# Graph-attention layer: ten row tiles transposed by TensorE instead of eight, xn on GpSimd, squares loaded in smaller pieces

**Profiler page.** How to read it: one execution, slowest core, us unless ns; L and a number is a source line. 1 busy time by engine, 2 the same in 40 slices (tenths; PEclk the granted TensorE clock), 3 DMA queues, 4 the chain that set the end, 5 groups by cost and what they waited for, 6 DMA issues and landing times.

```text
span 717.2 us, 7435 instructions
## 1 busy us (share of the span) xinstructions
PE 633.8 (88%) x2325; PEld 352.1 (49%) x2325; DVE 673.1 (94%) x1392; ACT 531.2 (74%) x422; POOL 182.6 (25%) x206
## 2 busy tenths in 40 slices
PE   4388897999879999799989999799997999979998
PEld 3244443555435554455444554355544554445554
DVE  3699999999989999999998999999999999999995
ACT  4377778678787778867788678876788777786772
POOL 0045311441224420343204441144311442000020
PEclk9699999999989999999998999999999999999999
DMA  8999989999999985999959999799879998967101
GB/s 242 253 283 276 235 245 280 245 228 184 287 287 243 247 269 130 284 223 257 276 174 270 226 220 243 213 253 242 258 149 268 257 231 273 261 157 138 59 1 58
DMA packets 180600, 160.00 MB, mean 223 GB/s; under 512 B 6992, under 2 KB 138192, under 8 KB 179664
## 3 DMA queue, kind: packets, MB, share of 16 engines
q1 hardware_dynamic: 180560, 159.52, 90.3%
HBM read 151.06 MB, written 8.45 MB: 222 GB/s over the span
## 4 chain that ended last, share of the span: by engine, by line
DVE 60%; PE 20%; issue 14%; ACT 3%; SPq 2%; DMA 1%; DVEq 0%; ACTq 0%
DVE block L324 26%; DVE sq_t L333 22%; PE yT_ps L413 14%; PE at_ps L404 4%; DVE xn L341 4%; DVE out_sb L355 2%; DVE part_max L324 2%; ACT block L273 2%; SPq L174 1%; DMA adj_sq<-in_adj_dram 1%; DVE z_inv L338 1%; PE side_ps L419 1%; DVE neg_max L379 1%; DVE f_new L349 1%; ACT block L300 0%
## 5 line engine op out<-in xcount | busy, mean ns | idle before, releaser
L413 PE MATMUL yT_ps<-block,xn 128*128 128x512 f32 x1024 | 494.2, 606 | 28.2 <-ACT yT_sb L280 27.9
L300 ACT ACTIVATE block<-block,neg_max 128x2048 f32<-128x2048 f32 x128 | 256.6, 2005 | 166.9 <-DVE neg_max L379 166.9
L333 DVE STREAM_TRANSPOSE sq_t<-adj_sq 128x1024 f32<-128x1024 f32 x128 | 275.6, 2153 | 9.5 <-DMA adj_sq<-in_adj_dram 9.5
L413 PEld LDWEIGHTS yT_ps<-block,xn 128*128 128x128 f32 x1024 | 181.6, 197 | 159.1 <-issue 156.2
L273 ACT ACTIVATE block<-f_all,f_new 128x2048 f32<-128x2048 f32 x128 | 254.5, 1989 | 1.0 <-DVE f_new L362 1.0
L404 PEld LDWEIGHTS at_ps<-ident,adj_pe 128*128 128x128 f32 x1024 | 158.6, 205 | 165.4 <-DVE part_max L324 83.4
L404 PE MATMUL at_ps<-ident,adj_pe 128*128 128x128 f32 x1024 | 173.0, 294 | 36.4 <-DVE part_max L324 34.9
L324 DVE CUSTOM_DVE_ANT_0 block<-at_ps,block 128x512 f32<-128x512 f32 x256 | 168.8, 707 | 9.0 <-PE at_ps L404 8.9
L324 DVE CUSTOM_DVE_ANT_0 block<-sq_t,block 128x1024 f32<-128x1024 f32 x128 | 158.0, 1234 | 0.0
L238 POOL TENSOR_TENSOR products<-x_in,wa_rows 128x512 f32<-128x512 f32 x56 | 71.9, 1283 | 322.2 <-DVE part_max L324 253.8
L253 POOL TENSOR_TENSOR out_sb<-x_in,bias_sb 128x512 f32<-128x512 f32 x32 | 42.2, 1321 | 180.9 <-DVE part_max L324 142.9
(11 more groups left out here) (23 smaller groups left out, 44.4 us busy)
## 6 DMA issues: line engine op xcount, KB each, us to landing
adj_pe<-in_adj_dram SPq DMA_DIRECT2D x32, 2048.0 KB, 11.7
adj_sq<-in_adj_dram SPq DMA_DIRECT2D x128, 512.0 KB, 12.2
x_in<-in_x_dram SPq DMA_DIRECT2D x8, 1024.0 KB, 5.9
f_all<-f_dram SPq DMA_DIRECT2D x7, 1024.0 KB, 4.9
out_dram<-out_sb SPq DMA_DIRECT2D x7, 1024.0 KB, 10.4
bias_sb<-in_L_gnn_bias_dram SPq DMA_DIRECT2D x1, 1024.0 KB, 10.3
out_dram<-out_sb SPq DMA_DIRECT2D x4, 256.0 KB, 2.0
f_dram<-f_new SPq DMA_DIRECT2D x7, 8.0 KB, 8.1
```

The source lines that it names most:

```text
L300: act.activation(E, E, ACT.Exp, bias=neg_max[:, k % 4:k % 4 + 1], scale=1.0, accum_out=z_sum[:, k % 4:k % 4 + 1]).then_inc(exp_done, 1)
L333: dve.transpose(sq_t[:].rearrange("p (c a) -> p c a", a=SQ), square[:, m]).then_inc(sq_made, 1)
L413: pe.matmul(yT_ps[:, c, :], xn[:, k % (LAG + 1), :], block[:, k % BLOCK_BUFS, cols(c)], start=(n == 0), stop=(n == BLOCKS - 1)).then_inc(m ...
```

**Starting point.**

| | before |
|---|---|
| time, median of 3 runs (lowest to highest) | 719.51 us (719.17 to 720.59) |
| profiled execution: its time; its span | 718.95 us; 717.2 us |
| busy of the span: VectorE (DVE) | 673.1 us (94%) |
| TensorE matmuls (PE) | 633.8 us (88%) |
| ScalarE (ACT); GpSimd (POOL) | 531.2 us (74%); 182.6 us (25%) |
| mean granted TensorE clock | 0.969 |
| moved by DMA; mean rate; share of the 16 engines' span | 160.00 MB; 223 GB/s; 90.3% |
| VectorE waiting for the squares to land (L333) | 9.5 us |
| TensorE waiting for the copy of yT at the turn of a batch (L413) | 27.9 us in 7 waits |
| chain that ended last: DVE; PE; issue; ACT | 60%; 20%; 14%; 3% |

**Computes.**

```python
# x: [8, 2048, 128], adj: [8, 2048, 2048], W: [128, 128], all float32
h = einsum('bnf,fo->bno', x, W)
f1, f2 = h @ a1, h @ a2
e = f1 + swapaxes(f2, 1, 2)              # e[b, i, j] = f1[i] + f2[j]
e = where(e >= 0, e, 0.2 * e)
attention = softmax(adj * e, axis=1)     # over i, the rows of adj
out = einsum('bij,bjo->bio', attention, h) + bias + x
```

**Modification.** Two more row tiles for TensorE, xn on GpSimd, squares in pieces.

TensorE transposes ten row tiles (1280 rows) of each block in three chunks of 512, 512 and 256 columns, each with a PSUM bank of its own, where eight tiles went through three banks in turn. VectorE transposes and multiplies the other 768 rows in place of 1024, and has four `multiply` parts per block in place of three. VectorE keeps the reciprocal; the product that writes `xn` is made by GpSimd, once per block, ahead of that block's `dot` or `add_bias`. TensorE's order alternates one transposed chunk and one multiplied chunk. The squares of a unit come in 24 DMAs of 64 KB, the four quadrants in turn, in place of four of 512 KB.

```diff
--- before.py
+++ after.py
@@ -18,7 +18,7 @@
 UNIT_BUFS = 3
 BLOCK_BUFS = 5
 LAG = 2
-AT_BANKS = 3
+SQ_LOAD = 4
 
 
 def gat_kernel(
@@ -45,12 +45,13 @@
     TOTAL = B * BLOCKS
     ALL_UNITS = B * UNITS
 
-    PE_CHUNKS = CHUNKS // 2
-    PE_ROWS = PE_CHUNKS * CHUNK
-    PE_TILES = PE_ROWS // P
+    PE_TILES = 10
+    PE_ROWS = PE_TILES * P
     PER_CHUNK = CHUNK // P
+    PE_CHUNKS = -(-PE_TILES // PER_CHUNK)
     SQ_ROWS = N - PE_ROWS
     SQUARES = SQ_ROWS // SQ
+    SQ_LOADS = QUADS * SQUARES // SQ_LOAD
     PARTS = PE_CHUNKS + 1
 
 
@@ -103,7 +104,7 @@
         a12 = sb("a12", [P, 2])
 
         yT_ps = psum("yT_ps", [P, CHUNKS, CHUNK])
-        at_ps = psum("at_ps", [P, AT_BANKS, CHUNK])
+        at_ps = psum("at_ps", [P, PE_CHUNKS, CHUNK])
         side_ps = psum("side_ps", [P, CHUNK])
 
         weights_landed = sem("weights_landed")
@@ -143,7 +144,7 @@
 
         code = ctx.enter_context(nc.Block())
 
-        LAST_BANKS = [at_ps[:, i, :] for i in range(AT_BANKS)] + [side_ps[:]]
+        LAST_BANKS = [at_ps[:, i, :] for i in range(PE_CHUNKS)] + [side_ps[:]]
         assert len(LAST_BANKS) == CHUNKS
 
         def wait(eng, s, value):
@@ -170,9 +171,12 @@
                 wait(sp, at_made, PE_CHUNKS * consumed)
                 sp.dma_start(adj_pe[:, slot], adj_by_tile[b, s, :, 0:PE_TILES]).then_inc(pe_landed[slot], 16)
                 wait(sp, sq_made, consumed)
-                for q in (0, 2, 1, 3):
-                    sp.dma_start(adj_sq[quad(q), slot], adj_by_square[b, s, q, :, PE_ROWS // SQ:]
-                                 ).then_inc(sq_landed[slot], 16)
+
+                for c in range(0, SQUARES, SQ_LOAD):
+                    for q in (0, 2, 1, 3):
+                        some = slice(PE_ROWS // SQ + c, PE_ROWS // SQ + c + SQ_LOAD)
+                        sp.dma_start(adj_sq[quad(q), slot, c:c + SQ_LOAD], adj_by_square[b, s, q, :, some]
+                                     ).then_inc(sq_landed[slot], 16)
 
             def load_x(b):
 
@@ -253,14 +257,23 @@
                 pool.tensor_tensor(out_sb[:, rows_of(part), :], x_in[:, b % 2, rows_of(part), :],
                                    bias_sb[:, rows_of(part), :], ALU.add).then_inc(x_added, 1)
 
+            def normalise(k):
+                b, n = k // BLOCKS, k % BLOCKS
+                pool.wait_ge(inv_done, k + 1)
+                wait(pool, mm_done, CHUNKS * (k - LAG))
+                pool.tensor_tensor(xn[:, k % (LAG + 1), :], x_in[:, b % 2, n, :],
+                                   z_inv[:, k % 4:k % 4 + 1].broadcast_to([P, F]), ALU.mult).then_inc(xn_done, 1)
+
+            pool.wait_ge(x_landed[0], 16)
             for k in range(TOTAL):
                 b, n = k // BLOCKS, k % BLOCKS
+                if k > 0:
+                    normalise(k - 1)
                 if n in DOT_STEPS and b + 1 < B:
-                    pool.wait_ge(s_done, PARTS * (k + 1))
                     dot(b + 1, DOT_STEPS.index(n))
                 if n in ADD_STEPS:
-                    pool.wait_ge(s_done, PARTS * (k + 1))
                     add_bias(b, ADD_STEPS.index(n))
+            normalise(TOTAL - 1)
 
         @code.scalar
         def _(act):
@@ -316,7 +329,8 @@
 
                 if part < PE_CHUNKS:
                     dve.wait_ge(at_made, PE_CHUNKS * k + part + 1)
-                    at, where = at_ps[:, (PE_CHUNKS * k + part) % AT_BANKS, :], cols(part)
+                    where = slice(part * CHUNK, min((part + 1) * CHUNK, PE_ROWS))
+                    at = at_ps[:, part, 0:where.stop - where.start]
                 else:
                     dve.wait_ge(sq_made, k + 1)
                     at, where = sq_t[:], slice(PE_ROWS, N)
@@ -328,18 +342,14 @@
                 u, m = k // PER_UNIT, k % PER_UNIT
                 slot = u % UNIT_BUFS
                 if m == 0:
-                    dve.wait_ge(sq_landed[slot], 16 * QUADS * (u // UNIT_BUFS + 1))
+                    dve.wait_ge(sq_landed[slot], 16 * SQ_LOADS * (u // UNIT_BUFS + 1))
                 square = adj_sq[:, slot].rearrange("p c (a m) -> p m c a", m=PER_UNIT)
                 dve.transpose(sq_t[:].rearrange("p (c a) -> p c a", a=SQ), square[:, m]).then_inc(sq_made, 1)
 
-            def normalise(k):
-                b, n = k // BLOCKS, k % BLOCKS
+            def invert(k):
                 dve.wait_ge(exp_done, k + 1)
+                wait(dve, xn_done, k - 3)
                 dve.reciprocal(z_inv[:, k % 4:k % 4 + 1], z_sum[:, k % 4:k % 4 + 1]).then_inc(inv_done, 1)
-                dve.wait_ge(inv_done, k + 1)
-                wait(dve, mm_done, CHUNKS * (k - LAG))
-                dve.tensor_scalar(xn[:, k % (LAG + 1), :], x_in[:, b % 2, n, :], z_inv[:, k % 4:k % 4 + 1], None,
-                                  ALU.mult).then_inc(xn_done, 1)
 
             def sum_dots(b, kind):
                 dve.wait_ge(multiplied, 3 * (len(DOT_STEPS) * (b - 1) + UNITS * (kind + 1)))
@@ -369,7 +379,7 @@
                 for part in range(PE_CHUNKS):
                     multiply(k, part)
                 if k > 0:
-                    normalise(k - 1)
+                    invert(k - 1)
                 if n in SUM_STEPS and b + 1 < B:
                     sum_dots(b + 1, SUM_STEPS.index(n))
                 if n in RESIDUAL_STEPS and b > 0:
@@ -380,7 +390,7 @@
                                   ).then_inc(max_done, 1)
                 if k + 1 < TOTAL:
                     transpose_squares(k + 1)
-            normalise(TOTAL - 1)
+            invert(TOTAL - 1)
             for c in range(2, CHUNKS):
                 dve.wait_ge(mm_done, CHUNKS * (TOTAL - 1) + c + 1)
                 dve.wait_ge(o_made, CHUNKS * (B - 2) + c + 1)
@@ -393,15 +403,14 @@
         def _(pe):
             def transpose_chunk(k, c):
                 u, m = k // PER_UNIT, k % PER_UNIT
-                slot, at = u % UNIT_BUFS, PE_CHUNKS * k + c
+                slot = u % UNIT_BUFS
                 if m == 0 and c == 0:
                     pe.wait_ge(pe_landed[slot], 16 * (u // UNIT_BUFS + 1))
 
-                before = at - AT_BANKS
-                wait(pe, s_done, PARTS * (before // PE_CHUNKS) + before % PE_CHUNKS + 1 if before >= 0 else 0)
-                for r in range(PER_CHUNK):
+                wait(pe, s_done, PARTS * (k - 1) + c + 1)
+                for r in range(min(PER_CHUNK, PE_TILES - c * PER_CHUNK)):
                     tile = adj_pe[:, slot, c * PER_CHUNK + r, :].rearrange("p (i m) -> p m i", m=PER_UNIT)
-                    last = pe.transpose(at_ps[:, at % AT_BANKS, r * P:(r + 1) * P], tile[:, m], ident[:])
+                    last = pe.transpose(at_ps[:, c, r * P:(r + 1) * P], tile[:, m], ident[:])
                 last.then_inc(at_made, 1)
 
             def multiply_chunk(k, c):
@@ -444,21 +453,16 @@
                 last.then_inc(first_made, 1)
 
             pe.wait_ge(wa_ready, 2)
-            transpose_chunk(0, 0)
-            transpose_chunk(0, 1)
+            for c in range(PE_CHUNKS):
+                transpose_chunk(0, c)
             pe.wait_ge(first_drained, CHUNKS)
             for k in range(TOTAL + LAG):
                 j = k - LAG
-                if k + 1 < TOTAL:
-                    transpose_chunk(k + 1, 0)
-                if j >= 0:
-                    multiply_chunk(j, 0)
-                    multiply_chunk(j, 1)
-                if k + 1 < TOTAL:
-                    transpose_chunk(k + 1, 1)
-                if j >= 0:
-                    multiply_chunk(j, 2)
-                    multiply_chunk(j, 3)
+                for c in range(CHUNKS):
+                    if c < PE_CHUNKS and k + 1 < TOTAL:
+                        transpose_chunk(k + 1, c)
+                    if j >= 0:
+                        multiply_chunk(j, c)
                 side(k)
             for c in range(CHUNKS):
                 if c < 2:
```

**After the run.** New time over old: 0.9175, so faster.

The changed kernel takes 660.35 us (median of 4 runs, 659.89 to 660.87), against 719.51 us before. A fourth execution of the kernel before was slow, at 1065.99 us, and is left out. The ratio is 0.9175 (95% interval 0.9157 to 0.9193).

What follows compares the result with a forecast made beforehand. VectorE bounds the kernel before, TensorE after: 591 us for 128 blocks, 25 us products by W, 28 us batch turns and 40 us head and tail make 684 us; some 5 us for meshing gives 689 us, range 674 to 708.

Steps and rivals of the forecast that it cites:

- The main cause: Dense blocks: VectorE's block falls from about 5.1 to about 4.45 us, and TensorE takes over at about 4.62 us.
- TensorE's block: TensorE per block: 4.38 us plus 0.235 us for two more transposes, about 4.62 us, 591 us for 128 blocks.
- 28 us of waits: TensorE at the turns of a batch: 28 us added to its work.
- 28 products by W at 0.9 us: TensorE's products by W: 28 of them add about 0.9 us each, 25 us.
- 40 us: Head and tail of the kernel, where neither engine is dense: about 40 us.
- 5 us for bad meshing: Whole span: the engines will not mesh perfectly, so some 5 us is added to 684 us.
- VectorE's block after the change at 4.45 us: VectorE per block: falls to about 4.45 us, 83 us less over 128 blocks if nothing else takes over.
- 0.20 us for xn's leaving: VectorE per block: moving xn away frees about 200 ns of issue time (306 ns with its overlap).
- the forecast's starting value, 5.1 us: VectorE in the kernel before: a block costs about 5.1 us.
- The rival named, slower DMA through small pieces: Loading: 24 pieces per unit cut the rate from 223 to 215 GB/s, 160 MB last 744 us; chance of slower 0.05.

**Why the prediction was wrong in size.**

**The main cause was forecast and is shown.** Two of VectorE's eight row tiles' worth of transposing went to TensorE, and the limit moved from VectorE's 4.9 to 5.1 us per dense block to TensorE's 4.61 us; after, TensorE is over 99% busy from 220 to 320 us. Ten tiles alone, with neither of the other edits, took the kernel from 718.58 to 675.93 us, 42.7 us of a gain of 59. With twelve tiles it took 687.74 us: more tiles now cost TensorE's time. The shares of the edits overlap. With eight tiles and the other edits kept, the kernel took 693.14 us, and a part of that is not VectorE's: up to 171 us its chain runs through SyncE's issuing of the small pieces. In mid span, where VectorE does bind it, a batch took 79.9 us, against 78.3 us with ten tiles and 85.4 us in the kernel before (means of three): with xn gone, VectorE's block of eight tiles takes 4.61 us there. So 42.7 us is what the two tiles bring alone, and not what they add to the other edits.

**TensorE's block was sized right.** The forecast took 4.38 us for eight transposes and eight passes and added two transposes at 0.47/4 us each: 4.62 us. The trace after shows 4.61.

**The step that failed: 28 us of waits were carried over.** At the turn of a batch ScalarE copies the finished sums, yT, out of PSUM, and TensorE may start the next batch's sums in a bank only after its copy. The forecast added to TensorE's work the 27.9 us in which it had waited, before, for ScalarE's copy of yT at the turns of the batches. After, these waits are none. Work out the span after: 128 blocks of 4.605 us are 589 us, 28 products by W at 0.9 us are 25 us, and 658.1 - 589 - 25 = 44 us are left for head, tail and the rest, where the forecast had 40 us and 5 us for bad meshing. Without the 28 us the forecast would have said 661 us.

A turn of the kernel before shows what set the length of such a wait:

```profile
115.58 2.05 DVE L333 STREAM_TRANSPOSE sq_t<-adj_sq 128x1024 f32<-128x1024 f32 x1
115.68 0.63 PE L404 MATMUL at_ps<-ident,adj_pe 128*128 128x128 f32 x4
115.69 2.00 ACT L300 ACTIVATE block<-block,neg_max 128x2048 f32<-128x2048 f32 x1 [0.98 <-DVE neg_max L379]
117.56 0.65 DVE L324 CUSTOM_DVE_ANT_0 block<-at_ps,block 128x512 f32<-128x512 f32 x1
...
117.70 1.99 ACT L273 ACTIVATE block<-f_all,f_new 128x2048 f32<-128x2048 f32 x1
...
119.59 1.05 ACT L280 COPY yT_sb<-yT_ps 128x512 f32<-128x512 f32 x2
...
120.29 3.62 PE L413 MATMUL yT_ps<-block,xn 128*128 128x512 f32 x4 [3.99 <-ACT yT_sb L280]
...
120.48 2.03 DVE L333 STREAM_TRANSPOSE sq_t<-adj_sq 128x1024 f32<-128x1024 f32 x1
```

ScalarE's copy stands behind an exponential that had waited for VectorE's maximum (0.98 us at this step, 166.9 us in all), so VectorE's pace set its time; VectorE's block took 120.48 - 115.58 = 4.90 us. TensorE arrived 3.99 us ahead of the copy. Three banks in turn had let it transpose the next block's first chunk at 115.68 us, 1.88 us before VectorE took up the first chunk of the block before, at 117.56 us. The wait was the slack of an engine that is not the limit, and by the trace only the 8.9 us in which VectorE then waited for TensorE's tiles could have reached the end.

The change works on both sides of this. Each chunk now has a bank of its own, and TensorE transposes into it only when VectorE has taken the same chunk of the block before. The kernel with eight tiles and all the other edits shows this side at a turn where VectorE still binds:

```profile
446.81 0.65 DVE L338 CUSTOM_DVE_ANT_0 block<-at_ps,block 128x512 f32<-128x512 f32 x1
...
447.74 0.63 PE L413 MATMUL at_ps<-ident,adj_pe 128*128 128x128 f32 x4
...
449.51 1.10 PE L422 MATMUL yT_ps<-block,xn 128*128 128x512 f32 x2 [1.14 <-ACT yT_sb L293]
```

TensorE's transposes start 0.93 us after VectorE's product in place of 1.88 us before it, 2.81 us later, and the wait is 1.14 us in place of 3.99, 2.85 us shorter. In the changed kernel VectorE is also the faster engine, the copies come earlier, and nothing is left:

```profile
107.11 1.05 ACT L293 COPY yT_sb<-yT_ps 128x512 f32<-128x512 f32 x2
108.06 2.01 ACT L313 ACTIVATE block<-block,neg_max 128x2048 f32<-128x2048 f32 x1
...
108.22 1.02 PE L422 MATMUL yT_ps<-block,xn 128*128 128x512 f32 x2
```

The first two copies end at 108.16 us, and the pass that needs the first of them starts at 108.22 us, in its turn. By these turns, a bank for each chunk takes away the larger part of such a wait and VectorE's speed the rest; no run changes the banks alone. That the waits are gone is not free of conditions: with ten tiles and the pieces but xn left on VectorE they were 8.1 us, and moving ScalarE's copies ahead of the leaky sum there removed them and took the time from 671.95 to 664.18 us.

**The second size that was off: xn.** The forecast put VectorE's block after the change at 4.45 us, and counted 0.20 us for xn's leaving. Right after the start, where nothing holds VectorE up, the block takes 29.54 - 25.41 = 4.13 us:

```profile
25.41 1.55 DVE L347 STREAM_TRANSPOSE sq_t<-adj_sq 128x768 f32<-128x768 f32 x1
...
28.41 0.16 DVE L352 RECIPROCAL z_inv<-z_sum 128x1 f32<-128x1 f32 x1
28.49 0.94 DVE L338 CUSTOM_DVE_ANT_0 block<-sq_t,block 128x768 f32<-128x768 f32 x1
...
29.54 1.56 DVE L347 STREAM_TRANSPOSE sq_t<-adj_sq 128x768 f32<-128x768 f32 x1
```

With xn kept on VectorE and all else as changed it takes 4.48 us there (25.30 to 29.78 us), so xn's leaving freed 0.35 us: the reciprocal now holds the engine up for 0.08 us, and for 0.19 us where xn waits for its result, besides xn's own 0.20 us. The rest of the 0.32 us is in the forecast's starting value, 5.1 us where the dense block above took 4.90. With xn kept on VectorE the block took 4.53 us in mid span, which leaves 0.08 us of slack per block under TensorE's 4.61, and the kernel took 671.95 us. So the move, with GpSimd's new order, was worth 11.6 us although TensorE binds, and 8.7 us with the squares in four large loads (675.93 to 667.24 us).

**The rival named, slower DMA through small pieces, did not come with ten tiles.** The share of the DMA engines fell from 90.3% to 82.2%, and with four large loads in place of the pieces the kernel was slower, at 667.24 us. Its trace shows the price: the first squares land later, and once GpSimd's `add_bias` waits 12.55 us for a store with xn queued behind it, which starves TensorE for 5.12 us. With eight tiles, where a unit has 32 pieces in place of 24, the queue does tell: their issuing makes 25% of the chain that ended last.

**What to carry to other kernels.**

When a change moves the limit from one engine to the next, size the new limit by its dense stretches, and don't add the waits that it had while it was the faster engine: ask what set the length of each, and how far ahead the buffers let the faster engine run. Then ask how much slack the other engine keeps per round; here 0.08 us per block left 8 us of waits at the turns, 0.48 us left none. Work moved to an idle in-order engine inherits the waits of what stands ahead of it in that queue.

**What the runs showed of the hardware.**

**GpSimd and VectorE exclude each other on some operations.** VectorE, then GpSimd, in the changed kernel:

```profile
278.54 2.02 DVE L338 CUSTOM_DVE_ANT_0 block<-sq_t,block 128x768 f32<-128x768 f32 x1
...
278.48 1.27 POOL L242 TENSOR_TENSOR products<-x_in,wa_rows 128x512 f32<-128x512 f32 x1
279.82 1.32 POOL L246 TENSOR_TENSOR products<-products 128x256 f32<-128x256 f32 x1
```

The square product takes 0.95 us where GpSimd is idle (in the kernel with xn on VectorE, at 99.44 us). Here it takes 2.02 us: it ends 0.81 us after GpSimd's product ends at 279.75. GpSimd's next operation, 0.73 us otherwise, takes 1.32 us and ends 0.58 us after VectorE's product does at 280.56. One engine seems to stand still until the other is done. In the changed kernel 26 of the 128 square products overlap such a GpSimd product by more than 0.2 us, at a mean of 1.83 us, which is why the mean of all is 1137 ns. The kernel before held GpSimd's products back until VectorE had finished its own, and they fell on the square transposes, which took 2.18 us there on average, against 2.12 where GpSimd did nothing. The Trainium skill says it in "SBUF — State Buffer", section "SBUF: two separate sides": a VectorE operation with two SBUF inputs and a GpSimd operation that reads SBUF take the shared port pair as an exclusive lock for the whole instruction, and the other blocks. The trace agrees, with the two lengths above. What the extra time costs under TensorE's limit no run measures; in a kernel that VectorE bounds it would lie on the path.

**TensorE's clock after a stop.** In the kernel before, TensorE was busy for 0.31 us between 116 and 120 us, at a turn, and the granted clock between 120 and 122 us was 0.56 of full speed, near the lower of its two levels, 1.2 and 2.4 GHz. The four passes above took 3.62 us where four take 1.88 us elsewhere. From 124 us on it was at 1.00. In the changed kernel it is at 1.00 in each 100 us from 120 to 620 us, and no turn stops TensorE there.
